# Late modulation blocks summed in attention, three homes for x, and chunk 0 grown with the lead, in an attention block on 8 cores

### Which function is being tuned?

```python
mod = (_silu(c) @ wmod).reshape(B, 6, 1, -1)          # wmod: 1024 x 6144, 24 MB
sa, ca, ga, sb, cb, gb = (mod[:, i] for i in range(6))
ga = (2 * (ga >= 0) - 1) * jnp.maximum(jnp.abs(ga), 0.25)   # gb in the same way
h = _layernorm(x) * (1 + ca) + sa                     # x: 2 x 2048 x 1024
Q, K = apply_rope(h @ Wq), apply_rope(h @ Wk)         # 32 query heads, 8 key heads of 32
V = h @ Wv
x = x + ga * (softmax(causal(Q K^T / sqrt(32))) V @ Wo)
h = _layernorm(x) * (1 + cb) + sb
x = x + gb * (h @ W.T + b + routed low-rank part)
```

### Which lines change?

The 32 late blocks are loaded one by one into three buffers during attention and summed by VectorE there, five in each of the groups 0 to 3 and four in groups 4 to 6, at steps 8, 13, 18, 23 and 28 of the group's steps; the silu row goes through DRAM to a home in SBUF for them. The gates are finished after group 6. x of chunk 2 has a third home, and x of chunk 3 is loaded when chunk 0 is turned. All four value tiles of chunk 0 grow with the lead, for which accumulators take six PSUM banks, and chunk 1's turns lie between chunk 0's. Keys of the chunks 1 to 3 are grown a block at a time, both tiles side by side. wq has four homes of its own, its first four low parts are taken by VectorE, and the rows of ones in kst are written right after the query splits. The diff, cut:

```diff
-LATE = NBLK // BLK_PER_PIECE - LEAD
...
-LATE_IN = (2, 4, 4, 4, 2)
...
+LATE = NBLK - BLK_PER_PIECE * LEAD
+LATE_BUFS = 3
+LATE_GROUPS = HKV - 1
+LATE_IN = [LATE // LATE_GROUPS + (g < LATE % LATE_GROUPS) for g in range(LATE_GROUPS)] + [0]
+LATE_FIRST, LATE_STRIDE = 8, 5
+LEAD_SLOT = (0, 1, 2, 3, 4, 5, 6, 2)
+LEAD_BEFORE = (None,) * 7 + (2,)
...
+TURNS = [(0, 0), (0, 1), (0, 2), (0, 3), (1, 0), (0, 4), (1, 1), (0, 5), (1, 2), (0, 6), (1, 3), (0, 7), (1, 4), (1, 5), (1, 6), (1, 7)]
+TURNS += [(n, k) for n in (2, 3) for k in range(KB)]
...
+ACC_BANKS = (0, 1, 2, 3, 6, 7)
...
+        X_AT = [(xa, xa_in, 1), (xb, xb_in, 1), (xc, xc_in, 1), (xa, xa_in, 2)]
...
+                def load_late(j):
+                    if j >= LATE_BUFS:
+                        sp.wait_ge(mod_out, BLK_PER_PIECE * LEAD + j - LATE_BUFS + 1)
+                    first = (BLK_PER_PIECE * LEAD + j) * P
+                    sp.dma_start(stage_l[j % LATE_BUFS][:, :], io["wmodT"][first:first + P, :]).then_inc(late_in[j % LATE_BUFS], 16)
...
+                def load_wq(p):
+                    if p == 0:
+
+                        sp.wait_ge(tp_done, LAST_TURN[2] + 1)
+                    if p == 2:
+                        sp.wait_ge(tp_done, LAST_TURN[3] + 1)
+                    src = rows(io["wq"])[:, :, p * M_PER_PIECE * P:(p + 1) * M_PER_PIECE * P]
...
                 def load_x(n, half):
-                    if n >= 2 and half == 0:
-
-                        sp.wait_ge(tp_done, (1 if n == 2 else n) * KB)
+                    if n == 2 and half == 0:
+
+                        sp.wait_ge(mod_out, 2 * BLK_PER_PIECE)
+                    if n == 3 and half == 0:
+                        sp.wait_ge(tp_done, LAST_TURN[0] + 1)
                     src = io["x"][n * CH:(n + 1) * CH, :].rearrange("(a p) c -> p a c", p=P)
                     part = slice(half * TT // 2, (half + 1) * TT // 2)
...
                     load_x(0, half)
-                load_piece(("mod", 0))
                 sp.dma_start(wk_raw[:, :, :], rows(io["wk"])).then_inc(wk_in, 16)
                 sp.dma_start(wv_raw[:, :, :], rows(io["wv"])).then_inc(wv_in, 16)
-                for j in range(1, 4):
-                    load_piece(("mod", j))
-                load_x(1, 0)
-                load_piece(("mod", 4))
-                load_x(1, 1)
-                load_piece(("mod", 5))
+                load_lead(0)
+                load_lead(1)
+                for half in range(2):
+                    load_x(1, half)
+                for j in range(2, 5):
+                    load_lead(j)
+                sp.wait_ge(silu_copied, 1)
+                sp.dma_start(SILU[0:1, :], silu[0:1, :]).then_inc(silu_out, 16)
+                load_lead(5)
                 load_rope(0)
                 for j in range(6, LEAD):
-                    load_piece(("mod", j))
-                sp.dma_start(mask_f[:, :, :], io["mask"]).then_inc(mask_in, 16)
+                    load_lead(j)
                 for half in range(2):
                     load_x(2, half)
+                for half in range(2):
+                    load_x(3, half)
+                sp.dma_start(mask_f[:, :, :], io["mask"]).then_inc(mask_in, 16)
                 for n in range(CHUNKS):
-                    late = [("mod", j) for j in range(LATE_FROM[n], LATE_FROM[n + 1])]
-                    for piece in late[:1]:
-                        load_piece(piece)
-                    (_, i0, m0), (_, i1, m1) = rot_units(n)
-                    store(n, i0, m0)
-                    for piece in late[1:2]:
-                        load_piece(piece)
-                    store(n, i1, m1)
+                    if n == 2:
+                        load_wq(0)
+                        load_wq(1)
+                    if n == 3:
+                        load_wq(2)
+                        load_wq(3)
+                    for _, i, m in rot_units(n):
+                        store(n, i, m)
                     load_rope(n + 1)
-                    for piece in late[2:]:
-                        load_piece(piece)
-                    if n == 1:
-                        for half in range(2):
-                            load_x(3, half)
-                    if n == 2:
-                        load_piece(("wq", 0))
-                        load_piece(("wq", 1))
-                load_piece(("wq", 2))
-                load_piece(("wq", 3))
                 is_stored(CHUNKS * KVB - 2)
                 is_stored(CHUNKS * KVB - 1)
-                sp.wait_ge(tp_done, CHUNKS * KB)
+
+                sp.wait_ge(wlo_done, 1 + M_PER_PIECE)
                 load_k(0, slice(0, T), first_k)
...
                     shift_rows(g)
                     if g == 0:
+                        for i in (NROT - 2, NROT - 1):
+                            is_stored(i)
+                        sp.wait_ge(silu_out, 16)
+                        sp.dma_start(silu_late[:, :], SILU[0:1, :].broadcast_to((P, C))).then_inc(silu_in, 16)
+                        for j in range(LATE_BUFS):
+                            load_late(j)
+                    for j in range(sum(LATE_IN[:g]), sum(LATE_IN[:g + 1])):
+                        if j + LATE_BUFS < LATE:
+                            load_late(j + LATE_BUFS)
+                    if g == HKV - 1:
                         sp.wait_ge(mod_final, 2)
-                        sp.wait_ge(scores_ready, NS // 4)
                         for gi, first in enumerate((2 * KB, 5 * KB)):
                             sp.dma_start(GATES[gi, :].rearrange("(k p) -> p k", p=P),
                                          mod[:, first:first + KB], allow_slow_non_contiguous=True).then_inc(gates_out, 16)
                     if g and g + NST - 1 < HKV:
 
                         sp.wait_ge(scores_ready, g * NS)
                         load_q(g + NST - 1, loaded[(g + NST - 1) % NST])
                         load_k(g + NST - 1, slice(0, T), loaded[(g + NST - 1) % NST])
...
+                def ones_rows(j):
+
+                    pool.wait_ge(q_lo, CHUNKS * KVB + j + 1)
+                    nc.gpsimd.memset(f32(kst[j][3 * D:3 * D + 2, :]), 1.0).then_inc(ones_done, 1)
+                    pool.wait_ge(ones_done, j + 1)
...
+                def block(j, w_rows, row):
+
+                    block_of = MOD_ORDER[j]
+                    nc.vector.tensor_tensor_reduce(w_rows, w_rows, row, 1.0, 1.0 if block_of // KB in (1, 4) else 0.0,
+                                                   ALU.mult, ALU.add, mod[:, block_of:block_of + 1]).then_inc(mod_out, 1)
+
...
+                def late_block(j):
+
+                    dve.wait_ge(late_in[j % LATE_BUFS], 16 * (j // LATE_BUFS + 1))
+                    if j == 0:
+                        dve.wait_ge(silu_in, 16)
+                    block(BLK_PER_PIECE * LEAD + j, stage_l[j % LATE_BUFS][:, :], silu_late[:, :])
...
+                for j in range(3, LEAD):
+                    modulation(j)
+                for u, i, _ in rot_units(0):
+                    rotate(0, u, i)
+                sums_of(2, 0)
+                variance(2)
+                norm(2)
+                for u, i, _ in rot_units(1):
+                    rotate(1, u, i)
+                sums_of(3, 0)
+                variance(3)
+                norm(3)
+                for u, i, _ in rot_units(2):
+                    rotate(2, u, i)
+                for m in range(QB // 2):
+                    weight_low(WQ_SPLIT + m)
...
+                    g, s = divmod(n, NS)
+                    if s >= LATE_FIRST and (s - LATE_FIRST) % LATE_STRIDE == 0:
+                        late = (s - LATE_FIRST) // LATE_STRIDE
+                        if late < LATE_IN[g]:
+                            late_block(sum(LATE_IN[:g]) + late)
+                    if n == LATE_GROUPS * NS:
+                        final_gates()
...
-                    for u, _, a in v_units(0)[:PART_V]:
+                    for u, _, a in v_units(0):
                         v_part(0, u, a, k, k + 1)
 
-                for k in range(KB):
-                    turn(0, k)
-                    if k >= PART_LAG:
+                for n, k in TURNS[:seq(0, KB - 1) + 1]:
+                    turn(n, k)
+                    if n == 0 and k >= PART_LAG:
                         lead_parts(k - PART_LAG)
                 for k in range(KB - PART_LAG, KB):
+                    turn(1, k - PART_LAG)
                     lead_parts(k)
-                turn(1, 0)
-                turn(1, 1)
-                for u, _, a in v_units(0)[PART_V:]:
-                    v_part(0, u, a, 0, KB)
-                    turn(1, 2 * (a - PART_V) + 2)
-                    turn(1, 2 * (a - PART_V) + 3)
-                turn(1, 6)
-                turn(1, 7)
                 for n in range(1, CHUNKS):
-                    for u, _, m in rot_units(n):
-                        rot_product(n, u, m)
+                    for k in range(KB):
+                        if KB - PART_LAG + k < KB and n == 1:
```

(179 more changed lines are left out.)

175 lines of the change are left out of this document (77 added, 98 removed).

### What does the profiler show before the change?

How to read it: one execution, slowest core, us unless ns; L and a number is a source line. 1 busy time by engine, 2 the same in 40 slices (tenths; PEclk the granted TensorE clock), 3 DMA queues, 4 the chain that set the end, 5 groups by cost and what they waited for, 6 DMA issues and landing times.

```text
span 714.7 us, 9908 instructions; the slowest of 8 cores (703.4 to 714.7 us)
## 1 busy us (share of the span) xinstructions
PE 602.6 (84%) x3884; PEld 392.8 (55%) x3884; DVE 424.9 (59%) x762; ACT 274.3 (38%) x512; POOL 291.8 (41%) x168
## 2 busy tenths in 40 slices
PE   2569796699503985899999999999999899979997
PEld 2458595589402654445454545454544446858785
DVE  4786654841624784466767676767674550757342
ACT  0424570442020000455555555646555433352310
POOL 1423761546060012353636465464646445241000
PEclk8587899699855998699999999999999899998999
DMA  7996668472876731004021131304000431740011
GB/s 228 318 311 203 183 178 262 130 255 81 281 212 164 172 91 61 1 1 78 13 47 46 24 68 18 73 7 85 3 1 3 134 117 21 262 146 1 30 41 48
DMA packets 82769, 78.54 MB, mean 110 GB/s; under 512 B 58081, under 2 KB 64609, under 8 KB 81954
## 3 DMA queue, kind: packets, MB, share of 16 engines
q1 hardware_dynamic: 82722, 77.91, 38.4%
HBM read 67.27 MB, written 10.49 MB: 109 GB/s over the span
## 4 chain that ended last, share of the span: by engine, by line
PE 62%; DMA 15%; DVE 9%; POOL 5%; SPq 4%; ACT 2%; issue 2%; DVEq 0%; ACTq 0%; POOLq 0%
PE ps L1422 14%; PE ps L1436 11%; PE ps L1396 10%; PE ps L1584 8%; DMA stage<-in_wmodT 7%; PE ps L1363 5%; PE ps L1447 5%; PE ps L1379 3%; DMA stage_g<-in_wT 3%; PE ps L1470 2%; DMA xa<-in_x 2%; POOL wq L687 2%; DVE stage L1023 2%; DVE stats L1031 1%; SPq L498 1%
## 5 line engine op out<-in xcount | busy, mean ns | idle before, releaser
L1119 DVE TENSOR_REDUCE maxp<-ps 128x1 f32<-128x512 f32 (+2 forms) x320 | 182.7, 605 | 103.0 <-PE ps L1396 63.5
L951 ACT ACTIVATE probs<-ps 128x512 f32<-128x512 f32 (+1 forms) x320 | 162.3, 533 | 152.0 <-PE ps L1425 77.6
L771 POOL TENSOR_TENSOR probs<-probs,probs 128x1920 f32<-128x1920 f32 (+3 forms) x64 | 151.9, 2378 | 125.1 <-ACT probs L951 116.6
L1422 PE MATMUL ps<-qst,kst 98*128 98x512 f32 (+1 forms) x320 | 138.2, 439 | 11.7 <-POOL kst L747 10.0
L1396 PE MATMUL ps<-kst,qst 96*128 96x512 f32 (+2 forms) x320 | 125.6, 410 | 10.4 <-DMA qst<-q_scratch 6.9
L1422 PEld LDWEIGHTS ps<-qst,kst 98*128 98x128 f32 x320 | 61.4, 193 | 87.8 <-ACT probs L951 53.4
L1023 DVE CUSTOM_DVE_ANT_0 stage<-stage,ps 128x1024 f32<-128x1024 f32 x48 | 56.6, 1218 | 68.3 <-DMA stage<-in_wmodT 68.1
L1436 PE MATMUL ps<-probs,v 128*32 128x512 f32 (+15 forms) x1024 | 86.0, 409 | 0.0
L1363 PE MATMUL ps<-hT_own,wq 128*128 128x512 f32 x192 | 52.5, 421 | 31.0 <-DVE mod L1023 31.0
L1396 PEld LDWEIGHTS ps<-kst,qst 96*128 96x128 f32 x320 | 63.6, 201 | 15.6 <-DMA qst<-q_scratch 7.6
L1363 PEld LDWEIGHTS ps<-hT_own,wq 128*128 128x128 f32 x192 | 38.3, 205 | 39.1 <-issue 31.4
(11 more groups left out here) (117 smaller groups left out, 656.0 us busy)
## 6 DMA issues: line engine op xcount, KB each, us to landing
stage<-in_wmodT SPq DMA_DIRECT2D x24, 1024.0 KB, 12.4
xa<-in_x SPq DMA_DIRECT2D x6, 1024.0 KB, 10.5
kst<-k_scratch SPq DMA_DIRECT2D x24, 256.0 KB, 4.6
qst<-q_scratch SPq DMA_DIRECT2D x96, 64.0 KB, 3.0
k_scratch<-qhl SPq DMA_DIRECT2D x8, 512.0 KB, 4.3
stage<-in_wq SPq DMA_DIRECT2D x4, 1024.0 KB, 6.7
q_scratch<-qhl SPq DMA_DIRECT2D x8, 512.0 KB, 3.3
stage_g<-in_wo SPq DMA_DIRECT2D x8, 512.0 KB, 3.7
```

The lines of the kernel that those rows point to most:

```text
L771: nc.gpsimd.tensor_tensor(both, both, probs[second % PB][:, 2 * j + 1:NT, :, :], ALU.add).then_inc(pair_added, 1)
L951: nc.scalar.activation(probs[tile % PB][:, u0:u1, :, :].rearrange("p u h r -> p (u h r)"), s_exp[:, n % 2, 0:(u1 - u0) * P], ACT.Exp, scal ...
L1119: nc.vector.tensor_reduce(maxp[:, g % 2, u, t0 // ROUND_TILES:t0 // ROUND_TILES + 1], s_max[:, r % RING_BUFS, 0:(t1 - t0) * P], AX.X, ALU. ...
L1422: ins = nc.tensor.matmul(s_exp[:, n % 2, 0:(u1 - u0) * P], kst[i][0:3 * D + 2, k * P:(k + 1) * P], qst[i][0:3 * D + 2, u0:u1, :], start=Tr ...
```

### How fast was the old version?

| | before |
|---|---|
| median time, us (3 runs) | 721.03 (720.04 to 727.87) |
| profiled execution, time, us | 717.06 |
| its span on core 5, us | 714.7 |
| PE busy, us (share) | 602.6 (84%) |
| DVE busy, us (share) | 424.9 (59%) |
| ACT / POOL busy, us | 274.3 / 291.8 |
| granted TensorE clock, mean of core 5 | 0.908 |
| HBM read / written, MB | 67.27 / 10.49 |
| chain that ended last: PE / DMA / DVE / POOL | 62% / 15% / 9% / 5% |

### What did the forecast say?

TensorE was taken to wait for late data ahead of attention, and in attention for loads delayed by the SP queue's order. -54 + 53.5 + 6.5 = +6 turned 721 into 727 us, 80% between 707 and 742.

### Did it help?

Slower: a run takes 11.7% more time than it did.

The changed kernel took 807.91 us (median of 4 runs, 801.01 to 820.51), the kernel before 722.16 us in the runs beside it: ratio 1.1174, 95% interval 1.1051 to 1.1296. It became 12% slower.

What follows compares the result with a forecast made beforehand.

Steps and rivals of the forecast that it cites:

- a gain of 54 us: Ahead of attention: an earlier chunk 1, two vanished waits and an earlier kst fill, less new waits, save 54 us.
- chunk 1 starting at 66 us: Ahead of attention: chunk 1's keys start near 66 us instead of 79.01, a gain of 13 us.
- the two idle stretches that go: TensorE's waits before chunk 3's turns (late x) and before the fourth query product (last modulation sum) vanish: -12 and -31 us.
- 4 us of new waits: Ahead of attention: 4 us allowed for TensorE newly waiting on VectorE's normalising.
- the maxima's scores at 178 us: Ahead of attention: the first scores come near 178 us instead of 229.43.
- The stalls by the order of the queue: Attention: queries and keys behind late-block loads stall TensorE about 12.5 us in groups 1-3, 8 in 4 and 5: 53.5 us.
- 1.3 us for each slow restart: Attention: TensorE restarts slowly after each of the five stalls, 1.3 us each, 6.5 us added in all.
- VectorE's added work fits its 11.3 idle us a group: Attention: the work added to VectorE fits into its 11.3 idle us per group, so it gives back none of the gain.

### Why was the prediction right and wrong?

The forecast was 727 us (707 to 742), about as long as before; measured were 807.91 us against 722.16. The main cause of the measured outcome is the order of the SP queue, which issues loads one after the other, in attention. The loads of late modulation blocks wait for earlier blocks to be summed, and the queries and keys for the group after the next stand behind them. TensorE then sat idle five times, 56.4 us in all, and ran slowly after it. With the queries and keys issued first and nothing else changed, the kernel took 727.36 us and not 807.91: 80.6 of the 85.8 us lost. In attention and behind it the forecast had 60 us more (53.5 of stalls and 6.5 of slow restarts) and the traces have 143.4: 56.4 of stalls for keys, 57 of matmuls at a lower clock and 12 of other waits in the six groups from the second to the seventh, and 18 in the first group and behind attention.

- Ahead of attention, the prediction forecast a gain of 54 us: by chunk 1 starting at 66 us, by the two idle stretches that go and 4 us of new waits, and the maxima's scores at 178 us. The sum was right: the scores came at 178.59 us and attention started 54.2 us earlier. Its terms were not all: chunk 1 starts at 72.42 us, so 6.6 us are won there and not 13, and the new waits hardly came: from chunk 1's start to the query products it took 78.2 us (72.42 to 150.66) in place of 93.1 (79.01 to 172.07), where 85 were forecast. The two errors cancel, which is luck. Part of the missing 6.4 us at chunk 1 may be VectorE's waits for GpSimd in the lead (the first 16 modulation blocks), whose silu row moved to SBUF too: its last sum ended at 61.71 us and not at 57.40. No run prices that.
- The stalls by the order of the queue were seen, and their length forecast as three of 12.5 and two of 8, 53.5 us; measured were 13.96, 13.72, 14.64, 7.43 and 6.69, 56.4 in all. Right.
- "1.3 us for each slow restart, 6.5 in all" was mis-sized, and it is the first step that failed. With queries and keys issued first, the matmuls of those six groups were busy 33 us less (251.51 us, from 284.86). After two of the stalls the granted clock stood at 0.50 for over 20 us though TensorE had no gap. The allowance rested on no row.
- "VectorE's added work fits its 11.3 idle us a group" failed next. Before, a sum took 1.22 us, with its silu row in PSUM, also inside an addition of GpSimd's. With the row in SBUF it took 2.417 us in the mean and up to 4.49 beside GpSimd's longest addition, and the score maxima, for which TensorE waits, stand behind it. With queries and keys issued first and each late block reduced by a plain sum of one input (the product with the silu row left out), a sum took 1.2 us and the kernel 687.81 us in place of 727.36: 39.6 us for this term. In the six groups that is 11.5 us of idle time and 22.4 us of matmuls at the low clock, so short waits cost clock too. The time itself would have fitted: with one input a group took 38.3 us, against 38.1 before. The Trainium skill, SBUF - State Buffer, section Who interferes with whom, states the rule that was missed: an operation of VectorE with two SBUF inputs contends with one of GpSimd that reads SBUF, and the later one waits for the whole of the other. The trace agrees, each delayed late sum ending 1.07 to 1.09 us behind GpSimd's addition.
- What the prediction left out altogether is the move of the gates' stores. They were issued early in attention before, far from any load that mattered, and now right ahead of the loads of wo, the weights of the output product. With the queries and keys first and the one-input sums, moving them behind those loads took 12.8 us off (687.81 to 674.97), and TensorE's wait for wo fell from 15.4 to 2.3 us. Some 5 us of the loads' delay was, once more, a wait handed on by the queue: the stores wait for the finished gates. They move 4 KB each as single elements: the page of DMAs from 295 to 325 us of the kernel before, where they lie nearly alone, had

```profile
DMA packets 2114, 0.04 MB, mean 1 GB/s; under 512 B 2096, under 2 KB 2112, under 8 KB 2112
```

The Trainium skill, DMA: Bandwidth & Descriptors, section Rules for kernel authors, says that a transfer whose last dimension isn't contiguous becomes one descriptor per element; with 2048 elements stored, the 2096 small packets agree.

The three edits, made one after the other, take off 80.6, 39.6 and 12.8 us, together 132.9: from 807.91 to 674.97 us. The last two steps leave the product with the silu row out, so they price the waits and are no kernel to use. The sizes also depend on the order in which they are made: with the sums cut to 64 of 1024 columns and the queue left as it was, only 6.5 us came back (801.37 us), which is within the noise: the stalls and the slow clock remained (53.7 us of waits for keys), and such a sum still took 1.572 us.

What stays open: why the clock came back within 9 us after three of the stalls and after over 20 us after two. What the real product would cost with its row in PSUM wasn't tried, as attention uses all eight banks.

### What carries over to other kernels?

A queue that issues loads in program order hands every wait on to all loads behind it: when a load that waits for a consumer is added, list what stands behind it and when that is due, and put what has the nearest due time first. A time measured for an operation holds for its operands where they lay when it was timed; moving one from PSUM to SBUF made it wait for GpSimd, from 1.22 to 2.417 us in the mean. A stall of TensorE is to be costed with the slow stretch behind it, which here came to more than half of the idle time itself (33 us on 57). Short waits can cost more clock than idle time: those behind the late sums came to 11.5 us of idle time and 22.4 us of slower matmuls.

### What did the runs show of the hardware that was not expected?

VectorE's wait for GpSimd came just as fully with a narrow operation as with a wide one. A two-input sum over 64 columns took 0.21 us when it met nothing and 3.18 us when an addition of 4.30 us had begun before it, ending 0.09 us behind it. The two lines are from the timelines of DVE and of POOL in the run with sums over 64 columns and the changed kernel's order of loads:

```profile
289.61 3.18 DVE L1054 CUSTOM_DVE_ANT_0 stage_l<-stage_l,silu_late 128x64 f32<-128x64 f32 x1
```

```profile
288.40 4.30 POOL L812 TENSOR_TENSOR probs<-probs,probs 128x1920 f32<-128x1920 f32 x1 [6.07 <-ACT probs L986]
```

So a narrow operation loses most for its size: with 64 columns a sum took 1.572 us in the mean of this run against 0.21 undisturbed, with 1024 columns 2.417 against 1.21. A one-input sum over 1024 columns took 1.2 us and was the cheaper one.
